# One ScalarE instruction for the high halves of both turns of a tile, with slots and banks dealt out anew

## What was changed

The second transpose takes channels 64 to 191 in place of 128 to 191, so that it fills 128 partitions: channels 64 to 127 a second time on the lower 64, channels 128 to 191 on the upper 64. `a_hi` and `a_b` become two parts of one tensor, as do `f_hi` and `f_b`, and one ScalarE instruction with 256 columns writes the rounded copies of both transposes. VectorE then writes the low half of channels 128 to 191 over the lower 64 partitions of `a_b` and `f_b`; the two halves have changed places, and the zeros in the low weights with them. The tables of slots and banks are new in many places.

```diff
-EMBED_SPAN_6 = [2, 2, 2, 2, 2, 2]
+EMBED_SPAN_6 = [2, 2, 2, 3, 2, 2]
-STATS1_6 = [2, 5, 8, 11, 14, 17]
+STATS1_6 = [2, 6, 8, 11, 14, 17]
-JOIN1_6 = [3, 5, 8, 11, 14, 17]
+JOIN1_6 = [2, 6, 8, 11, 14, 17]
-BIAS1_6 = [4, 6, 9, 12, 15, 18]
+BIAS1_6 = [3, 6, 9, 12, 15, 18]
-NORM1_6 = [4, 7, 9, 12, 15, 18]
+NORM1_6 = [4, 7, 10, 12, 16, 18]
-STATS2_6 = [7, 9, 12, 14, 17, 20]
+STATS2_6 = [7, 9, 12, 14, 18, 20]
-JOIN2_6 = [7, 9, 12, 14, 17, 20]
+JOIN2_6 = [7, 9, 12, 14, 18, 20]
-NORM2_6 = [8, 10, 13, 15, 18, 21]
+NORM2_6 = [8, 10, 14, 15, 18, 21]
-TURN2_6 = [10, 12, 14, 16, 19, 23]
+TURN2_6 = [10, 12, 15, 16, 19, 23]
 STEP_KINDS = [("rows", 0, 0), ("rows", 1, 0), ("rows", 2, 0), ("values", 0), ("values", 1),
               ("rows", 0, 1), ("rows", 1, 1), ("rows", 2, 1), ("values", 2), ("values", 3)]
-STEP_AT = [17, 18, 21, 22, 23, 24, 25, 26, 28, 31]
-STEP_BANK = [0, 0, 1, 1, 1, 1, 0, 0, 1, 0]
+STEP_AT = [17, 18, 21, 22, 23, 24, 25, 27, 28, 31]
+STEP_BANK = [0, 0, 1, 1, 1, 1, 1, 0, 0, 0]
 PROJ_6 = [15, 16, 21, 22, 27, 29]
-RESID_6 = [16, 17, 22, 23, 28, 30]
+RESID_6 = [16, 17, 22, 23, 28, 29]
-JOIN3_6 = [16, 18, 22, 23, 28, 30]
+JOIN3_6 = [16, 18, 22, 24, 28, 30]
-NORM3_6 = [17, 19, 23, 24, 29, 31]
+NORM3_6 = [17, 19, 24, 25, 29, 31]
-TURN3_6 = [18, 20, 25, 26, 30, 32]
+TURN3_6 = [18, 20, 25, 29, 31, 32]
-ROUTE = [2, 10]
+ROUTE = [2, 11]
-SUMEXP = [8, 17]
-UP = [6, 6, 8, 9, 14, 15, 16, 17]
+SUMEXP = [9, 17]
+UP = [6, 6, 8, 9, 14, 15, 15, 17]
-PROJ_BANK_6 = [1, 1, 0, 0, 0, 1]
+PROJ_BANK_6 = [1, 1, 0, 0, 1, 1]
...
-        a_hi = sb("a_hi", [128, 2, TOK], f32r)
+        a_both = sb("a_both", [128, 2, 2, TOK], f32r)
+        a_hi, a_b = a_both[:, 0], a_both[:, 1]
...
-                pe.transpose(turn_ps[0:LO, TT:2 * TT], rows[:, 128:EMBED], ident).then_inc(turned, 1)
+                pe.transpose(turn_ps[:, TT:2 * TT], rows[:, LO:EMBED], ident).then_inc(turned, 1)
...
-                    act.activation(a_hi[:, group % 2, cols], turn_ps[:, part], ACT.Copy)
-                    last = act.activation(a_b[0:LO, group % 2, cols], turn_ps[0:LO, TT + part.start:TT + part.stop],
-                                          ACT.Copy)
+                    last = act.activation(a_both[:, :, group % 2, cols], turned_both[:, :, part], ACT.Copy)
...
-                act.activation(f_hi[:, g.parity, cols], turn_ps[:, 0:TT], ACT.Copy)
-                act.activation(f_b[0:LO, g.parity, cols], turn_ps[0:LO, TT:2 * TT], ACT.Copy).then_inc(act_hi, 1)
+                act.activation(f_both[:, :, g.parity, cols], turned_both, ACT.Copy).then_inc(act_hi, 1)
...
-                act.activation(f_c[0:LO, g.parity, cols], f_b[0:LO, g.parity, cols].bitcast(f32),
+                act.activation(f_c[0:LO, g.parity, cols], f_b[LO:128, g.parity, cols].bitcast(f32),
...
-                    last = dve.tensor_tensor(a_b[LO:128, group % 2, cols],
-                                             turn_ps[0:LO, TT + part.start:TT + part.stop],
-                                             a_b[0:LO, group % 2, cols].bitcast(f32), ALU.subtract)
+                    last = dve.tensor_tensor(a_b[0:LO, group % 2, cols],
+                                             turn_ps[LO:128, TT + part.start:TT + part.stop],
+                                             a_b[LO:128, group % 2, cols].bitcast(f32), ALU.subtract)
```

More of the change, by code:

```diff
@@ L130 @@
 EVAC1_6 = [1, 4, 7, 10, 13, 16]
[L131 to L134 removed]
+EVAC1_7 = [1, 4, 5, 7, 9, 13, 16]
+STATS1_6 = [2, 6, 8, 11, 14, 17]
+STATS1_7 = [2, 5, 7, 9, 10, 14, 17]
+JOIN1_6 = [2, 6, 8, 11, 14, 17]
 JOIN1_7 = [3, 5, 7, 9, 11, 14, 17]
[L136 removed]
+BIAS1_6 = [3, 6, 9, 12, 15, 18]
 BIAS1_7 = [4, 6, 8, 10, 12, 15, 18]
[L138 removed]
+NORM1_6 = [4, 7, 10, 12, 16, 18]
 NORM1_7 = [4, 7, 8, 10, 12, 15, 18]
[L140 removed]
+STATS2_6 = [7, 9, 12, 14, 18, 20]
 STATS2_7 = [7, 9, 11, 13, 15, 17, 20]
[L142 removed]
+JOIN2_6 = [7, 9, 12, 14, 18, 20]
 JOIN2_7 = [7, 9, 11, 13, 15, 17, 20]
[L144 removed]
+NORM2_6 = [8, 10, 14, 15, 18, 21]
 NORM2_7 = [8, 10, 12, 14, 16, 18, 21]
[L146 to L147 removed]
+TURN2_6 = [10, 12, 15, 16, 19, 23]
+TURN2_7 = [10, 11, 13, 15, 17, 20, 23]
 STEP_KINDS = [("rows", 0, 0), ("rows", 1, 0), ("rows", 2, 0), ("values", 0), ("values", 1),
               ("rows", 0, 1), ("rows", 1, 1), ("rows", 2, 1), ("values", 2), ("values", 3)]
[L152 to L153 removed]
+STEP_AT = [17, 18, 21, 22, 23, 24, 25, 27, 28, 31]
+STEP_BANK = [0, 0, 1, 1, 1, 1, 1, 0, 0, 0]
 ORDER = sorted(range(len(STEP_AT)), key=lambda n: STEP_AT[n])
@@ L176 @@
 PROJ_6 = [15, 16, 21, 22, 27, 29]
-PROJ_7 = [14, 16, 17, 21, 22, 27, 29]
-RESID_6 = [16, 17, 22, 23, 28, 30]
+PROJ_7 = [14, 16, 16, 21, 22, 27, 29]
+RESID_6 = [16, 17, 22, 23, 28, 29]
 RESID_7 = [15, 17, 18, 22, 23, 28, 30]
-JOIN3_6 = [16, 18, 22, 23, 28, 30]
-JOIN3_7 = [15, 18, 18, 22, 23, 28, 30]
-NORM3_6 = [17, 19, 23, 24, 29, 31]
+JOIN3_6 = [16, 18, 22, 24, 28, 30]
+JOIN3_7 = [15, 18, 18, 22, 23, 29, 30]
+NORM3_6 = [17, 19, 24, 25, 29, 31]
 NORM3_7 = [17, 19, 20, 23, 24, 29, 31]
-TURN3_6 = [18, 20, 25, 26, 30, 32]
+TURN3_6 = [18, 20, 25, 29, 31, 32]
 TURN3_7 = [18, 21, 22, 24, 26, 30, 32]
@@ L194 @@
 EXP_7 = [4, 5, 6, 7, 12, 13, 14]
-SUMEXP = [8, 17]
-UP = [6, 6, 8, 9, 14, 15, 16, 17]
+SUMEXP = [9, 17]
+UP = [6, 6, 8, 9, 14, 15, 15, 17]
 DOWN_6 = [10, 11, 12, 18, 19, 23]
-DOWN_7 = [10, 11, 12, 13, 18, 19, 23]
-PROJ_BANK_6 = [1, 1, 0, 0, 0, 1]
-PROJ_BANK_7 = [1, 1, 1, 0, 0, 0, 1]
+DOWN_7 = [10, 11, 13, 13, 17, 19, 23]
+PROJ_BANK_6 = [1, 1, 0, 0, 1, 1]
+PROJ_BANK_7 = [1, 1, 0, 0, 1, 0, 1]
 ROUTE_BANK = [1, 1]
@@ L366, in vit_tower_kernel @@
         xn3 = sb("xn3", [TT, 2, EMBED], f32)
-        a_hi = sb("a_hi", [128, 2, TOK], f32r)
+        a_both = sb("a_both", [128, 2, 2, TOK], f32r)
+        a_hi, a_b = a_both[:, 0], a_both[:, 1]
         a_lo = sb("a_lo", [128, 2, TOK], f32r)
-        a_b = sb("a_b", [128, 2, TOK], f32r)
-        f_hi = sb("f_hi", [128, 2, WIDE], f32r)
+        f_both = sb("f_both", [128, 2, 2, WIDE], f32r)
+        f_hi, f_b = f_both[:, 0], f_both[:, 1]
         f_lo = sb("f_lo", [128, 2, WIDE], f32r)
-        f_b = sb("f_b", [128, 2, WIDE], f32r)
         f_c = sb("f_c", [LO + EXPERTS, 2, WIDE], f32r)
@@ L859, in norm1 @@
                                scale=rs1[:, tile % NT], bias=nb1[:, tile % NT]).then_inc(act_n1, 1)
+            turned_both = turn_ps[:, 0:2 * TT].rearrange("p (k c) -> p k c", k=2)
             def high_rows(tile):
@@ L1052, in set_attention @@
                 split_r(wq_hi_b[:, :], wq_lo_b[:, :], raw_q_b[:, :])
-                setup(dve.memset(wq_lo_b[LO:128, :].bitcast(f32), 0.0))
+                setup(dve.memset(wq_lo_b[0:LO, :].bitcast(f32), 0.0))
                 setup(dve.reciprocal(rec[:, :], scal[:, :]))
@@ L1090, in set_experts @@
                 split_r(wr_b[:, 0:EXPERTS], wr_b[:, EXPERTS:2 * EXPERTS], wr_f[:, 1])
-                setup(dve.memset(wr_b[LO:128, EXPERTS:2 * EXPERTS].bitcast(f32), 0.0))
+                setup(dve.memset(wr_b[0:LO, EXPERTS:2 * EXPERTS].bitcast(f32), 0.0))
                 assert done[0] == SET_ALL
```

7 lines of the change are left out of this document (2 added, 5 removed).

## What the kernel has to compute

```python
h = tok_layernorm(patches(x) @ W.T + b) * ln_w + ln_b
n = layernorm(h)
q, k, v = split(n @ Wqkv.T)                   # 12 heads of 16; each clipped and rounded to -4 .. 3
p = fake_quant(q @ k.T / N)                   # to 0 .. 7, no softmax
h = h + fake_quant(p @ v) @ Wproj.T + bproj
n = layernorm(h)
prob = softmax((n @ enc_w + enc_b) @ sw_w + sw_b); e = argmax(prob)
h = h + (gelu(n @ w1[e] + b1[e]) @ w2[e] + b2[e]) * max(prob)
```

## The kernel as it stood

| | |
|---|---|
| median of 3 runs (lowest, highest) | 1064.12 us (1060.9, 1066.42) |
| the profiled execution's own time | 1064.42 us |
| its span, first to last instruction | 1062.6 us |
| mean granted clock of TensorE | 0.963 |
| TensorE matmuls busy | 939.1 us (88%) |
| VectorE busy | 748.2 us (70%) |
| ScalarE busy | 704.2 us (66%) |
| GpSimd busy | 506.8 us (48%) |

### Profiler output for the unedited kernel

One profiled execution on the slowest core, in us unless ns is written; L12 is line 12 of the kernel. 1 busy time (PEld: TensorE's weight loads), 2 busy tenths in 40 slices (PEclk: granted clock), 3 DMA queues, 4 the chain that ended last, 5 costly groups with the idle time before them and its releaser, 6 DMA issues.

```text
span 1062.6 us, 24814 instructions
## 1 busy us (share of the span) xinstructions
PE 939.1 (88%) x8170; PEld 806.7 (76%) x8170; DVE 748.2 (70%) x2854; ACT 704.2 (66%) x1516; POOL 506.8 (48%) x890
## 2 busy tenths in 40 slices
...
## 3 DMA queue, kind: packets, MB, share of 16 engines
...
...
## 4 chain that ended last, share of the span: by engine, by line
PE 29%; DVE 10%; ACT 8%; issue 5%; POOL 1%; DVEq 0%; ACTq 0%; POOLq 0%
PE mixed_ps L768 6%; PE mixed_ps L778 6%; PE near_ps L637 4%; PE mixed_ps L628 4%; ACT relu L888 3%; PE near_ps L719 3%; PE scores_ps L699 2%; ACT hid L923 1%; PE turn_ps L650 1%; DVE st L1111 1%; DVE prob L1150 1%; DVE h L1212 1%; ACT o_a L911 1%; DVE k_b L1172 1%; ACT y L852 1%
## 5 line engine op out<-in xcount | busy, mean ns | idle before, releaser
L888 ACT ACTIVATE relu<-scores_ps,c_prob 98x784 uint16<-98x784 f32 x384 | 347.8, 906 | 137.9 <-PE scores_ps L699 126.1
L969 POOL TENSOR_TENSOR ve<-mv,const_sb 128x1 f32<-128x1 f32 x294 | 62.1, 211 | 469.6 <-DVE mv L1309 469.3
L637 PE MATMUL near_ps<-we,x_sb 128*128 128x192 f32 x1176 | 259.7, 344 | 14.1 <-DMA const_sb<-in_const 8.6
L637 PEld LDWEIGHTS near_ps<-we,x_sb 128*128 128x128 f32 x1176 | 200.2, 199 | 20.7 <-DMA const_sb<-in_const 8.6
L982 POOL TENSOR_TENSOR expd<-econst,below 128x8 f32<-128x8 f32 x98 | 166.3, 1699 | 32.9 <-DVE below L1239 32.9
L972 POOL TENSOR_TENSOR rs<-ve,const_sb 128x1 f32<-128x1 f32 x294 | 164.9, 561 | 23.2
L1150 DVE TENSOR_SCALAR prob<-relu 98x784 bf16<-98x784 uint16 x384 | 155.4, 405 | 9.3 <-ACT relu L888 0.7
L778 PE MATMUL mixed_ps<-w_sb,hid 128*128 128x192 f32 x784 | 149.6, 335 | 0.0
L778 PEld LDWEIGHTS mixed_ps<-w_sb,hid 128*128 128x128 f32 x784 | 128.8, 195 | 1.3
L923 ACT ACTIVATE hid<-mixed_ps,b_sb 128x384 f32<-128x384 f32 (+1 forms) x128 | 74.8, 584 | 53.1 <-PE mixed_ps L768 50.7
L1125 DVE TENSOR_SCALAR xn<-h,mv,rs 128x192 f32<-128x192 f32 x196 | 83.2, 425 | 23.6 <-POOL rs L972 23.0
...
## 6 DMA issues: line engine op xcount, KB each, us to landing
...
```

The lines of the kernel that those rows point to most:

```text
L637: pe.matmul(dst, x_sb[:, tile % X_RING, j], we[:, j], start=j == 0, stop=False)
L888: act.activation(relu16[:, u % 2], scores_ps[0:KEYS, 2 * (u % VISIT):2 * (u % VISIT) + 2, 0:2 * SEQ], ACT.Relu, scale=c_prob[0:KEYS, :]).t ...
```

## Expected

TensorE sets the pace, with about 5 us of holes a pass; holes, not work, can be won. From the profiled execution: 1064.4 - 43 + 14 - 3 + 1 - 4 = 1029.4, say 1030 us; range 1004 to 1058.

## Measured

The kernel now needs 5.4% less time.

| | before | after |
|---|---|---|
| median (lowest to highest) of 4 runs | 1064.34 us (1060.9 to 1066.42) | 1007.12 us (1003.56 to 1009.44) |
| ratio after / before, 95% interval | | 0.946 (0.942 to 0.950) |
| span of the profiled execution | 1062.6 us | 1004.6 us |
| mean granted clock of TensorE | 0.963 | 0.978 |

The changed kernel is 57 us, 5.4%, faster.

A forecast was written before the change was run, and what follows sets the result against it.

The forecast's parts named there:

- The four holes: TensorE's waits in slots 3, 5, 11 and 15, four profile lines, would vanish through reordering: -43 us (-22 to -54).
- new waits: Project 4 waiting for the choice in slot 3, plus three consumers closer behind their producers: +14 us (0 to +47).
- the clock: TensorE's drops to 1.2 GHz in 6 passes, right behind slots 3 to 6, would partly go: -4 us (0 to -8).
- (d): Slot 15: up 6 and a turn between up 5 and tile 0's project cover its 0.92 us wait for the gelu.
- (c): Slot 11: route 1 between the two downs covers the second down's 0.60 us wait for out_sb.
- (a): Slot 3: rows (2, 1) moves there from slot 2, tile 4's project to bank 1, removing its 0.44 us wait.
- (b): Slot 5: values 2 to bank 0 and an earlier nb remove tile 5's project's 1.10 us wait for values.
- the three close followers: Spread 1, slot 14's QK^T and slot 17's rows (0, 0), closer behind their producers: 0.2 us each a pass.
- the waits move: Rival: nb stays late for GpSimd's rs, so the 1.10 us wait moves to the spread; 1052 us, chance 0.20.
- One ScalarE instruction: One 256-column copy replaces two on ScalarE, about 387 ns, winning 0.03 us a turn: -3 us (0 to -30).
- The second turn: TensorE's second transpose loads 128 columns instead of 64, at most +28 ns each, mostly hidden: +1 us (0 to +5.5).
- The rival that was slower: VectorE waits for GpSimd within slots 6 and 18, 2.3 us in each place; 1081 us, chance 0.07.

The follow-up runs named there:

- e12: Kernel before with three moves only: up 6 to slot 15, route 1 to slot 11, rows (2, 1) to slot 3 with new step and project banks; 1029.80 us.
- e2: Kernel before with all new tables of slots and banks, keeping the two ScalarE copies and the old second turn; 1000.72 us.
- e7: Kernel before with only rows (2, 1) moved from slot 2 to slot 3 and the new banks of steps and six-tile project; 1050.87 us.
- e3: Changed kernel with JOIN1 and BIAS1 of tile 0 put back to slots 3 and 4, behind the choice; 1010.03 us.
- e1: Kernel before with the new second turn and the one ScalarE instruction, all tables as before; 1070.24 us.
- e8: Changed kernel with f_c's high half on partitions 64 to 127, so its copy reads and writes the same partitions; 1002.91 us.
- e9: Changed kernel with f_c copied from the lower 64 partitions of f_hi, same work but a wrong third of the low-weight product; 999.97 us.
- e4: Changed kernel with the old slot and bank tables for groups of seven tiles; 1001.61 us.
- e10: Kernel before with the new six-tile tables, the old seven-tile ones, and the two ScalarE copies of before; 996.64 us.

## Looking back

### Why the prediction held, and where it failed

Between the profiled executions, the span goes like this (us):

| | 12 steady passes | two passes around seven tiles | end | start and first pass |
|---|---|---|---|---|
| before | 735.4 | 134.1 | 91.0 | 102.1 |
| the three pieces (e12) | -31.7 | -4.0 | -1.9 | -1.7 |
| the other tables (e2) | -26.9 | +6.1 | -5.0 | +2.3 |
| one ScalarE instruction (after) | +2.8 | +1.8 | +0.3 | -0.1 |

e12's profiled execution is the fastest of its four, 4.6 us below their median. So the table gives 39 us to the three pieces and 24 to the other tables, where the medians give 33 and 29.

**What bounds the kernel: right.** TensorE with holes in it. Holes were won, no work: a pass has the same matmuls and is 4 us shorter.

**The four holes, -43 us, and new waits, +14.** The four lines went as forecast, and the sum of these two terms and the clock, -33 us, is what e12 measured (-33). That is luck, for the parts were not as forecast. Alone, (d) gave 0.86 us a pass of 0.90 that its waits had said, (c) 1.0 of 0.58, and (a) and (b) 0.28 of some 1.0 (20.3 us of waits in 15 passes, less 0.35 for the choice), since 0.87 us came back in slots 6 and 7. The step that failed here is "what is late next": the prediction named QK^T behind the relu, which did not change (24.3 to 23.9), and not the residual, which was next in line for the same bank. It stood in the trace of before, where up 1 starts 0.35 us after h is written and so could come no more than that earlier. VectorE before, slot 6:

```profile
424.32 0.34 DVE L1212 TENSOR_TENSOR h<-mixed_ps,h 128x192 f32<-128x192 f32 x1
```

TensorE before, up 1:

```profile
425.01 0.34 PE L768 MATMUL mixed_ps<-f_hi,w_hi_a 128*128 128x384 f32 x1
```

Of the new waits that the prediction named, project 4 for the choice came in e7 and e12, 0.29 us in 14 waits (0.35 forecast). In the changed kernel it is 0.6 us in one, since the other moves take it out too; of the three close followers the spread waits 0.9 us for the choice in 2 waits in all, rows behind the turn 0.6 in one, and QK^T's line did not grow. That is about 2 us in place of the 14.

**The early nb: wrong reason.** Hole (b) was said to hang on the move of tile 0's JOIN1 and BIAS1. e3 undoes it and nothing happens. The clips that left the place ahead of nb were enough. The rival "the waits move" rested on the same reason and fell with it: the spread waits for values once, 0.5 us.

**One ScalarE instruction, -3 us: wrong sign.** Measured +6.5 (e1) with the old tables, +6.4 between e2 and the changed kernel. The arithmetic on the pair was near: 379 ns against 387 forecast, and 0.04 to 0.05 us a turn won on ScalarE against 0.03. The failed step is the one under "VectorE, f_c, DMAs", where the swapped partitions were costed at nothing: f_c's read from the upper 64 cost 0.118 us behind it each time the next instruction stood ready, and VectorE's work around the experts' split came later, by 0.28 us at nb in e1. The first is shown by e8 and e9, the cause of the second is open. ScalarE's busy time on the page fell by 8.9 us and not by 30, though the durations of all its instructions fell by 30.4 (794.4 to 764.0): time in which two instructions overlap counts once there, so the engine's line is no plain sum of durations, as the text on the kernel before had it.

**The second turn, +1 us: nothing.** Its load takes 142 ns in place of 112. So a load of twice the columns takes a quarter longer and not twice as long, and the load rows agree less with the rule that the prediction set beside them than it said. From the second turn to the next matmul it is still 0.11 us:

```profile
238.24 0.27 PE L651 MATMUL turn_ps<-const_sb,xn 128*128 128x128 f32 x1
238.35 0.81 PE L637 MATMUL near_ps<-we,x_sb 128*128 128x192 f32 x4
```

**The clock, -4 us (0 to -8): the place right, the size too small.** The loss in steady passes was all of it won, some 9 us, and e7 alone shows 12 us less in steady passes, 3.4 of them from the slots. No steady pass of e12, e2 or the changed kernel has the low level in its profiled execution.

**"Tiles in seven-tile groups: no term": wrong.** +6.1 us in the middle, -5.0 at the end; 5.5 us between the medians of e4 and of the changed kernel, 4.1 between those of e10 and e2.

**What was costed at nothing.** The greatest miss is none of the priced terms: the moves of residuals, norms and turns, 29 us. I took them for housekeeping around the four holes. In part they are a second round of the same thing: of the 2.3 us a pass between e12 and e2, 0.83 in slots 6 and 7 and 0.24 in slot 3 take out waits that the first round had brought; the rest is not traced to a wait. That the time stayed inside the range is luck, because the misses went both ways: 29 us won here, about 6 lost with ScalarE's instruction and 4 to 6 with the seven-tile tables.

**The rival that was slower: no.** VectorE does wait more for GpSimd's rs ahead of xn (23.0 us in 35 waits before, 33.4 in 48 after), but 0.9 us at most, not 2.3, and TensorE's own wait for xn at the turns did not grow (9.2 us before, 7.4 after).
